# A two-layer attention kernel: maxima between the value tiles, first causal queries copied within SBUF, narrow neighbourhood values, and the output product in three short passes

## The diff under test

1. Causal and self: 16 tiles of values stand ahead of the loop, and after each tile one maximum (causal) or about one (self) follows, where before a whole bank of four tiles was followed by up to six or so items. The last two value tiles come after the first scores. Causal makes 16 items ahead of the loop in place of 24; the rest go beside it.
2. Causal: keys have a semaphore for each chunk, and the first units' queries are copied from SBUF to SBUF as soon as their chunk is there, where before they were read back from `q_d` in DRAM.
3. Neighbourhood: the value product takes the 32 columns of its head, where before it computed all 128.
4. Output product: the activations and the weights are split into high and low parts, and three `float32r` matmuls replace one fp32 matmul. ScalarE adds the layer 0 bias to the residual; VectorE makes the low parts, adds, and no longer adds the bias.
5. The loaded tokens of the second image have an SBUF tile of their own.

```diff
-AHEAD1 = causal_items(0) + causal_items(1)
+NAHEAD1 = 16
+AHEAD1 = (causal_items(0) + causal_items(1))[:NAHEAD1]
...
+        def ahead_causal(t):
+            return AHEAD1[t:t + 1]
+        def ahead_self(t):
+            last = NT - V_BANKS[-1][1] - 1
+            return AHEAD[len(AHEAD) * max(t - 1, 0) // last:len(AHEAD) * t // last]
...
# SyncE, causal projection, chunk c
-                        if c:
-                            hold(sp, c_qd, (b * G1 + g) * (2 * NCH * 16) + 32 * c)
+                        hold(sp, s_lo, gi * (2 * NCH) + 2 * (c + 1))
                         for u in range(QSLOTS):
-                            if CAUSAL_UNITS[u][1] == c - 1:
+                            if CAUSAL_UNITS[u][1] == c:
                                 if u < 2:
-                                    max_queries(u)
-                                score_queries(u)
-                        hold(sp, s_lo, gi * (2 * NCH) + 2 * (c + 1))
+                                    first_max_queries(u)
+                                first_score_queries(u)
...
+            def first_max_queries(u):
+                (j, c), slot = CAUSAL_UNITS[u], u % 2
+                src = QHc[D1 * j:D1 * j + D1, c * CH:(c + 1) * CH].bitcast(F32).rearrange("p (o n) -> p o n", o=1)
+                sp.dma_start(QM[0:D1, slot].bitcast(F32), src.to_broadcast([D1, NG1, CH])).then_inc(c_qm[slot], 16)
...
# TensorE, neighbourhood value product
+                        head = hp * (2 * D0) + (n // NT) * D0
...
-                                      Vb[0:BAND, cw * NB + lo + k, :],
+                                      Vb[0:BAND, cw * NB + lo + k, head:head + D0],
...
# TensorE, causal (self alike)
-                        pe.wait_ge(c_kb, gi * (NCH * H1 * 16) + NCH * H1 * 16)
+                        for x in range(max([y for _, y in CAUSAL_UNITS[:u]], default=-1) + 1, c + 1):
+                            pe.wait_ge(c_kb[x], (gi + 1) * (H1 * 16))
...
-                for n in range(NV):
-                    values(v, n)
-                    if n == 0:
-                        pe.wait_ge(s_lo, (v + 1) * (2 * NCH))
-                        pe.wait_ge(s_one, b * (3 * G0 + G1) + 3 * G0 + g + 1)
-                    for it in beside_values(AHEAD1, n):
-                        item(*it)
-                pe.wait_ge(s_pe, v * NV + NV)
+                for n in range(NV - 1):
+                    for i in range(V_BANKS[n][1]):
+                        value_tile("causal", v, n, i)
+                        for it in ahead_causal(V_BANKS[n][0] + i):
+                            item(*it)
+                pe.wait_ge(s_lo, (v + 1) * (2 * NCH))
+                pe.wait_ge(s_one, b * (3 * G0 + G1) + 3 * G0 + g + 1)
                 for n in range(NSTEP + 2):
+                    if n == 1:
+                        pe.wait_ge(s_pe, v * NV + NV - 1)
                     if n < NSTEP:
                         scores(n)
+                    if n == 0:
+                        values("causal", v, NV - 1)
...
# TensorE, output product
-                            pe.wait_ge(s_oy, n0 * 3 + (n - 1))
+                            pe.wait_ge(s_ol, n0 * 3 + (n - 1))
...
                     for k in range(KC):
-                        last = mm(SC[:, (n % 4) * 512:(n % 4) * 512 + CH], Wo[:, k, m * P:(m + 1) * P],
-                                  yT[:, c % 2, k, :], start=(k == 0), stop=(k == KC - 1))
+                        w = slice(m * P, (m + 1) * P)
+                        mm(bank, WoH[:, k, w], yH[:, c % 2, k, :], start=(k == 0), stop=False)
+                        mm(bank, WoH[:, k, w], yL[:, c % 2, k, :], start=False, stop=False)
+                        last = mm(bank, WoL[:, k, w], yH[:, c % 2, k, :], start=False, stop=(k == KC - 1))
...
# ScalarE, output product
+                    if c == 0:
+                        act.wait_ge(s_wo, b * 32 + 16 * (layer + 1))
+                        for m in range(KC):
+                            w = slice(m * P, (m + 1) * P)
+                            nc.scalar.activation(WoH[:, :, w], Wo[:, :, w], ACT.Copy).then_inc(s_wh, 1)
+                    for m in range(KC if c and layer == 0 else 0):
+                        n = (c - 1) * KC + m
+                        act.wait_ge(s_or[n % 2], n0 * KC * 8 + 16 * (n // 2 + 1))
+                        nc.scalar.activation(res[:, n % 2, :], res[:, n % 2, :], ACT.Identity,
+                                             bias=bproj[:, m:m + 1]).then_inc(s_ob, 1)
...
# VectorE, output product: lows(c) makes the low parts yL of a chunk, tiles(c) adds the residual
+                lows(0)
+                for m in range(KC):
+                    w = slice(m * P, (m + 1) * P)
+                    dve.wait_ge(s_wh, (b * 2 + layer) * KC + (m + 1))
+                    nc.vector.tensor_tensor(WoL[:, :, w], Wo[:, :, w], WoH[:, :, w].bitcast(F32), ALU.subtract)\
+                        .then_inc(s_wl, 1)
+                for c in range(1, NCH + 1):
+                    if c < NCH:
+                        lows(c)
+                    tiles(c - 1)
```

More of the change, by code:

```diff
@@ L192, in causal_beside @@
 def causal_beside():
-    items = [i for u in range(2, UNITS1) for i in causal_items(u)]
-    due = {STEP_AT[u, 0] - 1: sum(len(causal_items(v)) for v in range(2, u + 1)) for u in range(2, UNITS1)}
-    out, done, step = [[] for _ in range(NSTEP + 3)], 0, 1
+    items = [i for u in range(UNITS1) for i in causal_items(u)][NAHEAD1:]
+    due = {STEP_AT[u, 0] - 1: sum(len(causal_items(v)) for v in range(u + 1)) - NAHEAD1 for u in range(1, UNITS1)}
+    out, done, step = [[] for _ in range(NSTEP + 3)], 0, 0
     while done < len(items):
@@ L309, in build @@
         PHI1, PLO1 = (x[:, :].rearrange("p (s n) -> p s n", s=3) for x in (QHc, QLc))
-        yT, res, xs, sk, gt = o["yT"], o["res"], o["xs"], o["sk"], o["gt"]
+        xs, sk, gt = [o["xs0"], o["xs1"]], o["sk"], o["gt"]
+        yH, yL, res, WoH, WoL = o["yH"], o["yL"], o["res"], o["WoH"], o["WoL"]
         YF = YT[:, :, :].rearrange("p t c -> p (t c)")
@@ L434, in build @@
         c_lp = sem("c_lp")
-        c_kb = sem("c_kb")
+        c_kb = [sem(f"c_kb{i}") for i in range(NCH)]
         c_qm = [sem(f"c_qm{i}") for i in range(2)]
@@ L448, in build @@
         s_oy = sem("s_oy")
+        s_ol = sem("s_ol")
+        s_ob = sem("s_ob")
+        s_wh = sem("s_wh")
+        s_wl = sem("s_wl")
         s_om = sem("s_om")
@@ L513, in build, with v_bank @@
         NV = len(V_BANKS)
+        def v_bank(kind, n):
+            return VB[(n + (kind != "na")) % 2]
+        def ahead_causal(t):
[3 more added lines that the diff above has]
+            return AHEAD[len(AHEAD) * max(t - 1, 0) // last:len(AHEAD) * t // last]
         def v_copy(n, t0, w):
@@ L520, in v_split @@
         def v_split(kind, n, t0, w):
-            src = VB[n % 2][:, 0:w * P]
+            src = v_bank(kind, n)[:, 0:w * P]
             if kind == "causal":
@@ L549, in fetch @@
                 src = a["x"][b, part * w * P:(part + 1) * w * P, :].rearrange("(t p) c -> p t c", p=P)
-                eng.dma_start(xs[:, part * w:(part + 1) * w, :], src).then_inc(s_x[part], 16)
+                eng.dma_start(xs[b][:, part * w:(part + 1) * w, :], src).then_inc(s_x[part], 16)
         @block.sync
@@ L726, in max_queries, with first_score_queries @@
                 sp.dma_start(QM[0:D1, slot].bitcast(F32), src).then_inc(c_qm[slot], 16)
+            def first_max_queries(u):
+                (j, c), slot = CAUSAL_UNITS[u], u % 2
+                src = QHc[D1 * j:D1 * j + D1, c * CH:(c + 1) * CH].bitcast(F32).rearrange("p (o n) -> p o n", o=1)
+                sp.dma_start(QM[0:D1, slot].bitcast(F32), src.to_broadcast([D1, NG1, CH])).then_inc(c_qm[slot], 16)
+            def first_score_queries(u):
+                (j, c), slot = CAUSAL_UNITS[u], u % QSLOTS
+                r, cols = slice(D1 * j, D1 * j + D1), slice(c * CH, (c + 1) * CH)
+                for i in range(2):
+                    sp.dma_start(QA[D1 * i:D1 * i + D1, slot].bitcast(F32), QHc[r, cols].bitcast(F32))\
+                        .then_inc(c_qs[slot], 16)
+                src = QLc[r, cols].bitcast(F32).rearrange("p (o n) -> p o n", o=1)
+                sp.dma_start(QB[0:D1, slot].bitcast(F32), src.to_broadcast([D1, NG1, CH])).then_inc(c_qs[slot], 16)
             def offsets(dst, slot, g, u, semaphore):
@@ L790, in causal @@
                 for u in range(2, UNITS1):
+                    if u == 2:
+                        hold(sp, c_qd, (gi + 1) * (2 * NCH * 16))
                     hold(sp, c_am, gi * ITEMS1 + (CITEM_AT["row", u - 2, UT - 1, 0] + 1))
@@ L805, in causal @@
                         offsets(QB, u % QSLOTS, g, u, c_qs[u % QSLOTS])
-                hold(sp, c_kb, (gi + 1) * (NCH * H1 * 16))
+                for c in range(NCH):
+                    hold(sp, c_kb[c], (gi + 1) * (H1 * 16))
                 for slot in range(2):
@@ L891, in proj @@
                         tables(n // 2)
-                    values(gi, n)
```

(134 more changed lines are left out.)

23 lines of the change are left out of this document (11 added, 12 removed).

## The program it belongs to

```python
# x: (2, 48, 48, 512)
x = x + layer0(group_norm(x))
x = x + layer1(group_norm(x))

# layer 0: eight heads of 32 channels with 7x7 neighbourhood attention,
# eight heads of 32 channels with attention over all 2304 tokens
qkv = x @ W_qkv + b_qkv
out = concat([na_attention(qkv_na, rpb), self_attention(qkv_self)]) @ W_proj + b_proj

# layer 1: eight heads of 64 channels over all 2304 tokens = 16 x 48 (N x T)
att = q @ k.T / sqrt(64) + bias_t + bias_p      # two relative biases
att = where(causal in T, att, -inf)
y = softmax(att) @ v @ Wo
```

## Baseline

| | before |
|---|---|
| time | 4686.11 us (4680.96 to 4688.45) |
| profiled execution, its span | 4679.08 us, 4676.4 us |
| TensorE matmul (PE) busy | 4261.2 us, 91% |
| TensorE weight load (PEld) busy | 3241.6 us, 69% |
| VectorE (DVE), ScalarE (ACT), GpSimd (POOL) busy | 2609.9, 2695.8, 2608.4 us |
| share of PE in the chain that ended last | 74% |
| PE, output product records | 768, 253.0 us busy |
| PE, neighbourhood value product records | 2112, 288.2 us busy |

### Profiler output for the unedited kernel

One profiled execution on the slowest core, in us unless ns is written; L12 is line 12 of the kernel. 1 busy time (PEld: TensorE's weight loads), 2 busy tenths in 40 slices (PEclk: granted clock), 3 DMA queues, 4 the chain that ended last, 5 costly groups with the idle time before them and its releaser, 6 DMA issues.

```text
span 4676.4 us, 67611 instructions
## 1 busy us (share of the span) xinstructions
PE 4261.2 (91%) x22736; PEld 3241.6 (69%) x22736; DVE 2609.9 (56%) x6441; ACT 2695.8 (58%) x4575; POOL 2608.4 (56%) x2751
## 2 busy tenths in 40 slices
PE   5999999999987989889979999999999788989899
PEld 3877666666656777767659866666666476768686
DVE  3655777477554554545345657765775454646363
ACT  2755888578713545545336758875876154536372
POOL 1432888488804655646313438884886064738291
PEclk7999999999998989999989999999999899999999
DMA  5340000000042233232342400000000423232322
GB/s 189 75 100 15 18 18 9 18 18 18 9 119 86 80 86 90 72 105 57 107 148 58 90 18 18 19 6 19 19 17 28 133 69 103 57 102 63 103 62 95
DMA packets 188057, 294.21 MB, mean 63 GB/s; under 512 B 22660, under 2 KB 161890, under 8 KB 182314
## 3 DMA queue, kind: packets, MB, share of 16 engines
q1 hardware_dynamic: 185362, 285.17, 22.3%
q10 hardware_dynamic: 2352, 4.72, 0.3%
HBM read 163.41 MB, written 56.53 MB: 47 GB/s over the span
## 4 chain that ended last, share of the span: by engine, by line
PE 74%; DVE 8%; ACT 5%; POOL 5%; issue 3%; DMA 2%; SPq 2%; POOLq 0%; DVEq 0%; ACTq 0%
PE SC L852 38%; PE TP L852 18%; PE OV L852 13%; POOL QS L1778 4%; PE TP L962 3%; DVE YT L1571 2%; DVE cmax L1622 2%; ACT Pb L1323 2%; DVE cmax L1577 2%; ACT PHI L1328 2%; DMA q_d<-QLc 1%; PE TP L1175 1%; DVE un L1566 0%; PE TP L1098 0%; PE SC L1098 0%
## 5 line engine op out<-in xcount | busy, mean ns | idle before, releaser
L1778 POOL TENSOR_TENSOR QS<-Pb,PHI 128x384 fp32r<-128x384 f32 x1344 | 1318.8, 1011 | 413.0 <-ACT PHI L1328 412.0
L1791 POOL TENSOR_TENSOR QLc<-Pb,QHc 128x384 fp32r<-128x384 f32 x1008 | 998.5, 1016 | 761.2 <-ACT QHc L1359 745.8
L1323 ACT ACTIVATE Pb<-SC 128x768 f32<-128x768 f32 x864 | 701.5, 812 | 313.7 <-PE SC L852 302.4
L1357 ACT ACTIVATE Pb<-SC 128x768 f32<-128x768 f32 (+1 forms) x528 | 414.1, 784 | 352.5 <-PE SC L852 351.5
L1328 ACT ACTIVATE PHI<-SC 128x768 fp32r<-128x768 f32 (+1 forms) x864 | 573.7, 664 | 0.0
L1577 DVE TENSOR_REDUCE cmax<-SC 128x1 f32<-128x512 f32 x732 | 459.5, 628 | 115.7 <-PE SC L852 115.4
L852 PE MATMUL SC<-XN,Wg 128*128 128x384 f32 x1536 | 503.6, 490 | 17.3 <-SPq L470 16.3
L1577 DVE TENSOR_REDUCE cmax<-TP 128x1 f32<-128x512 f32 x708 | 449.5, 635 | 110.3 <-PE TP L852 110.0
L852 PE MATMUL SC<-QS,KST 128*128 128x384 f32 x1728 | 506.7, 374 | 1.7 <-issue 1.7
L852 PE MATMUL SC<-KST,QS 96*128 96x512 f32 (+3 forms) x1020 | 432.6, 428 | 42.9 <-DVE cmax L1577 27.2
L852 PEld LDWEIGHTS SC<-XN,Wg 128*128 128x128 f32 x1536 | 292.7, 191 | 220.5 <-issue 23.0
(11 more groups left out here) (165 smaller groups left out, 8197.3 us busy)
## 6 DMA issues: line engine op xcount, KB each, us to landing
QM<-q_d SPq DMA_DIRECT2D x96, 288.0 KB, 3.8
QB<-q_d SPq DMA_DIRECT2D x96, 288.0 KB, 3.7
res<-res_d SPq DMA_DIRECT2D x96, 192.0 KB, 2.4
KB<-KA SPq DMA_DIRECT2D x96, 192.0 KB, 3.9
QA<-q_d SPq DMA_DIRECT2D x192, 96.0 KB, 2.6
KST<-KH SPq DMA_DIRECT2D x48, 288.0 KB, 4.2
QB<-anx_d SPq DMA_DIRECT2D x96, 144.0 KB, 5.6
Wg<-in_wgrp SPq DMA_DIRECT2D x17, 768.0 KB, 4.2
```

The source lines that it names most:

```text
L1323: nc.scalar.activation(dst.rearrange("p (k n) -> p k n", k=2), ST[:, n % 2, :, 0:CH], ACT.Exp).then_inc(f_ex, 1)
L1357: nc.scalar.activation(Pb[:, o:o + w * CH].rearrange("p (k n) -> p k n", k=w), ST[:, n % 2, 0:w, 0:CH], ACT.Exp).then_inc(c_ex, 1)
L1778: nc.gpsimd.tensor_tensor(PLO[:, n % 3, k * CH:(k + 1) * CH], Pb[:, o:o + CH], PHI[:, n % 3, k * CH:(k + 1) * CH].bitcast(F32), ALU.subtract)\
L1791: nc.gpsimd.tensor_tensor(PLO1[:, n % 3, k * CH:(k + 1) * CH], Pb[:, o:o + CH], PHI1[:, n % 3, k * CH:(k + 1) * CH].bitcast(F32), ALU.subt ...
```

## Measured

Change in run time: +2.3%.

The kernel after takes 4792.76 us (median of 4 runs, 4790.49 to 4794.76) against 4687.28 us of the kernel before in the same comparison: a ratio of 1.0227 with a 95% interval of 1.0209 to 1.0245, slower by 105 us where 4390 us was forecast. The profiled execution has a span of 4792.4 us, with a mean granted TensorE clock of 0.896 in place of 0.958.

A forecast was written before the change was run, and what follows sets the result against it. It took TensorE to bound the causal loop, neighbourhood stage and output product, but not the stretch ahead of causal loops. Savings of 200 causal, 40 self, 40 neighbourhood and 20 output product gave 4386 us; expected 4390, between 4320 and 4470.

The forecast's parts named there:

- the narrow product: Neighbourhood stage: narrow values cut TensorE's work until ScalarE bounds it; 10 us in each of 4 groups, 40 us.
- the reloading of weights: Neighbourhood stage: reloading weights limits the gain from narrow values, estimated at 10 us per group; no separate size given.
- Causal: Ahead of each causal loop: 47.8 us becomes about 19 us; about 25 us saved in each of 8 groups, 200 us.
- the copied queries: Ahead of the causal loop: queries copied within SBUF in mid-projection should wait for nobody; 10.34 us of plain waiting before.
- Self: Ahead of the self loop: 31 us become about 20 with the same interleaving; 40 us over 4 groups.
- Output product: Output product: 48 short passes take 8.0 us against 10.32 us for 32 records; 5 us kept of each of four, 20 us.
- the split of the weights and the wait: Output product: weights are split first and a transpose waits for VectorE's low part, leaving 5 us saved of each of four.
- The sum: Whole kernel: the savings of all parts add to 300 us off 4686, so 4386 us.
- The way it gave for a slower outcome: Maxima still stall each value tile and VectorE holds up transposes and output products, ending near 4710 us; slower had chance 0.02.

## Looking back

### Why the prediction was wrong

**The main cause.** Computing only the 32 needed columns of each neighbourhood value product kept TensorE at the half clock (1.2 GHz) for nearly the whole neighbourhood stage, where with all 128 columns it ran at the full one (2.4 GHz) but for some 10 us at the entry. In the kernel before, the loop of a neighbourhood group ran at a mean granted clock of 0.95, and from the first group's projection to the second's it took 159 us; in the changed kernel it ran at 0.51 and took 245 us. That is about 85 us more in each of four groups, about 340 us. With the value product alone put back to 128 columns the changed kernel took 4445.5 us, 5.0% less than the 4679.9 us of the kernel before beside it; with the narrow product alone put into the kernel before it took 5024.6 us. Everything else in the change saves about 234 us; the narrow product costs about 347 us.

**The failed step.** The prediction was 4390 us, between 4320 and 4470 us, with a chance of 0.02 of slower; measured were 4792.8 us. It counted the narrow product as less work for TensorE, limited by ScalarE (busy for 80 of 100 us there) and by the reloading of weights, and put it down as 10 us saved per group. It took the clock of the stage, 0.97 in the row that it read, as given, and had no way to end slower through it. The clock is not given: in both kernels TensorE idles as it enters the stage (busy for 1.71 us between 126 and 130 us before, for 1.14 us after), and the clock falls to 0.50. With wide values it is back at 1.00 from 138 us on. With narrow ones it stays at 0.50 to the end of the group, although TensorE's records are back to back. With one unused matmul of 384 columns added to each narrow tile (the value product of one head's 128 queries, 72 tiles in a group) the clock came back to 1.00, after 20 to 68 us, and the kernel took 4697.7 us, less than without the added work.

The Trainium skill says, in "TensorE: Matmul & The Clock Gate", section "What's actually happening", that the default state is throttled and that activity releases the throttle. The trace agrees for the wide values, which went from 0.50 to 1.00 as their tiles followed one another; for the narrow ones it does not show the release: TensorE at 20.00 of 20 us busy, between 150 and 170 us, stayed at 0.50.

**Holding and regaining differ.** With the unused matmul in only the first 18 of 72 tiles of a group, the narrow tiles after them kept 1.00 for some 25 us, until TensorE waited 1.04 us between two pairs of heads; then the clock fell to 0.50 and stayed. The kernel before has the same wait at 1.00 throughout. With the unused matmul in those 18 tiles only the kernel took 4742.7 us. No run parts the wait from the length of the narrow stretch ahead of it, and what exactly the clock responds to was not measured.

**The saving was mis-sized too.** Even at full clock there was almost nothing to save: 15 tiles took 20.29 us with narrow values and 20.52 us with wide ones, about 1 us in a group of 72 tiles, not 10. The prediction named the reason, the reloading of weights, and gave it too little: a weight load took 192 ns with either width, and weight loads were busy for 9.83 of 10 us. The Trainium skill, in the same page, "TensorE: Matmul & The Clock Gate", section "LDWEIGHTS (loading the stationary operand)", has the load's time go by its number of columns. The trace agrees: loads of 128 columns took 192 ns, and those of 88 columns, in the same loop's transposes, 122 to 127 ns.

**Causal: the saving right, one wait not gone.** The forecast was 19 us from the first value matmul to the first score in place of 47.8 us, and about 25 us saved per group. The trace shows 17.7 to 19.2 us in six of eight groups. In the first group of each image it is 29.6 and 29.8 us, where it was 55.1 and 56.4 us: the prediction had the copied queries wait for nobody, and there TensorE still waits 9.3 and 10.0 us for them. With wide values put back each of the eight groups took 23 to 26 us less than before, 195 us together.

**Self: right.** Forecast were 31 us ahead of the loop turned into about 20, 10 us a group. The trace shows 20.1 us, and with wide values put back the four groups took 9.8 to 12.7 us less than before, 45 us together.

**Output product: the wrong sign.** Forecast were 5 us saved in each of four. Between the first transpose and the end of the last product pass, first image and then second: 85.9 and 84.0 us in layer 0, where it was 78.5 and 78.6 us, and 73.8 and 70.4 us in layer 1, where it was 74.2 and 73.7 us. That is about 9 us more in all. The 48 short passes do take 8.33 us in place of 10.32 us at full clock. But the first of them starts 11.0 and 10.7 us after the first transpose in layer 0, where it was 6.2 us, the layer 0 transposes wait up to 3.2 us at a time for VectorE's low parts, and the clock in that stage fell from 0.97 to 0.82. The prediction named the split of the weights and the wait and gave them too little; no run parts these three.

**The sum.** Without the neighbourhood the forecast was 260 us saved; with wide values the kernel took 234 us less than the kernel before. The forecast of the other parts was thus 26 us too high, nearly all of it in the output product. The way it gave for a slower outcome, maxima that still stall the value tiles, did not happen; what made the kernel slower was a part that it had counted as a gain.

### What to carry to other kernels

Ahead of cutting columns from matmuls in a stage that TensorE bounds, look at the granted clock there, at what drops it on entry and between parts, and at whether the stage regains it with the work that is left: less work at half clock cost 85 us per group where at full clock about 1 us was to be had. Before counting on a narrower moving operand, look at how busy the weight loads are: they did not shrink with it. Moving a wait ahead into a stage that covers it, as with the first causal queries, gave nearly all that the trace of before showed as idle in six of eight groups; in the first group of each image about 10 us of waiting was left.

### What was not expected of the hardware

- A TensorE that was busy for 60.00 of 60 us, with short matmuls, stayed at a granted clock of 0.50.
- The same narrow tiles ran at either clock, depending on what had come before: 90 records in 10 us after tiles with added work, 94 records in 20 us after a wait of 1.04 us.
- Adding a matmul whose result nobody reads to every tile made the changed kernel 95 us faster. The clock came back after about 20, 31, 68 and 68 us in the four groups of the same code.
